# Layer 1 of a two-layer kernel: dispatch weights normalised before they are turned, slots made as columns, the token maximum taken across partitions on GpSimd

**Profile.** How to read it: one execution, slowest core, us unless ns; L and a number is a source line. 1 busy time by engine, 2 the same in 40 slices (tenths; PEclk the granted TensorE clock), 3 DMA queues, 4 the chain that set the end, 5 groups by cost and what they waited for, 6 DMA issues and landing times. The chain is left out here.

```text
span 695.9 us, 15001 instructions
## 1 busy us (share of the span) xinstructions
PE 629.3 (90%) x4107; PEld 519.6 (75%) x4108; DVE 467.7 (67%) x1550; ACT 367.2 (53%) x819; POOL 268.9 (39%) x542
## 2 busy tenths in 40 slices
PE   4499999999772999999788999999999999999995
PEld 3388889988661999999535677778777777787773
DVE  4799899998524455545346677777787777877642
ACT  3489888898531444444113554544455545454552
POOL 1434667676545211111244343433444434332201
PEclk9699999999895899999999999999999999999999
DMA  5171122111014777776000000000000000000000
GB/s 147 32 244 47 54 65 72 53 53 55 26 44 143 239 237 233 231 238 208 23 15 9 8 17 16 5 11 15 15 15 15 15 15 8 11 13 8 9 8 15
DMA packets 39170, 46.73 MB, mean 67 GB/s; under 512 B 5152, under 2 KB 30816, under 8 KB 39136
## 3 DMA queue, kind: packets, MB, share of 16 engines
q1 hardware_dynamic: 35232, 39.24, 17.7%
q0 software_dynamic: 3328, 6.82, 3.5%
q10 hardware_dynamic: 576, 0.26, 0.1%
HBM read 34.58 MB, written 7.80 MB: 61 GB/s over the span
## 5 line engine op out<-in xcount | busy, mean ns | idle before, releaser
L450 PE MATMUL banks<-xg_cols,w 128*128 128x128 f32 x624 | 78.4, 280 | 0.3 <-ACT xg_cols L484 0.3
L450 PEld LDWEIGHTS banks<-xg_cols,w 128*128 128x128 f32 x624 | 75.0, 197 | 0.6 <-issue 0.6
L477 ACT ACTIVATE gate<-banks,b_cols 128x128 f32<-128x128 f32 x156 | 44.5, 368 | 58.2 <-PE banks L450 58.2
L509 DVE SCALAR_TENSOR_TENSOR hidden<-banks,b_cols,gate 128x128 f32<-128x128 f32 x156 | 44.2, 345 | 44.9 <-ACT gate L477 35.4
L1529 PE MATMUL banks<-ffn_w,act_cols 128*128 128x128 f32 x512 | 66.2, 278 | 0.7 <-ACT act_cols L1680 0.7
L1529 PEld LDWEIGHTS banks<-ffn_w,act_cols 128*128 128x128 f32 x512 | 60.6, 192 | 7.9 <-issue 6.4
L1523 PE MATMUL banks<-slots_cols,ffn_w 128*128 128x512 f32 x128 | 64.1, 606 | 0.8 <-ACT slots_cols L1695 0.8
L535 POOL DMA_DIRECT2D xg<-sorted_x x40 | 21.8, 546 | 80.9 <-PE banks L459 62.6
L1680 ACT ACTIVATE act_cols<-banks 128x512 f32<-128x512 f32 x64 | 38.2, 597 | 28.0 <-PE banks L1523 28.0
L1746 POOL TENSOR_TENSOR rstd_b<-mean_var_b,eps 128x2 f32<-128x2 f32 x16 | 3.1, 195 | 105.5 <-DVE mean_var_b L1815 105.5
L634 PE MATMUL banks<-h_cols,cm_Wk_now 128*128 128x256 f32 x128 | 40.6, 399 | 2.5 <-ACT h_cols L834 1.8
(11 more groups left out here) (246 smaller groups left out, 1591.3 us busy)
## 6 DMA issues: line engine op xcount, KB each, us to landing
w<-w_dram SPq DMA_DIRECT2D x39, 512.0 KB, 4.2
xg<-sorted_x POOLq DMA_DIRECT2D x40, 64.0 KB, 3.8
sorted_y<-y_rows SPq DMA_DIRECT2D x39, 64.0 KB, 3.1
x_in_rows<-x_dram SPq DMA_DIRECT2D x16, 128.0 KB, 2.2
x_res<-x_dram SPq DMA_DIRECT2D x16, 128.0 KB, 2.3
xa<-normed SPq DMA_DIRECT2D x16, 128.0 KB, 2.2
out_dram<-final SPq DMA_DIRECT2D x16, 128.0 KB, 1.8
stage<-normed SPq DMA_DIRECT2D x14, 128.0 KB, 2.1
```

Of the source, the lines that this page charges most:

```text
L450: last = pe.matmul(bank(u, k, c * P, (c + 1) * P), w1[parity][u][:, lo:lo + P], xg_cols[u][:, :], start=True, stop=True)
L477: act.activation(gate[u][:, c, :], bank(u, 2, c * P, (c + 1) * P), ACT.Sigmoid, bias=b1_cols[:, bass.ds(e1 * GC + XC + c, 1)]).then_inc(ga ...
L509: last = dve.scalar_tensor_tensor(hidden[u][:, c, :], bank(u, 1, c * P, (c + 1) * P), b1_cols[:, bass.ds(e1 * GC + c, 1)], gate[u][:, c, : ...
```

**Old kernel.**

- time, median of 3 runs: 699.93 us (698.56 to 700.29)
- profiled execution, first to last instruction: 695.9 us
- busy over the span: PE, DVE, ACT, POOL: 90%, 67%, 53%, 39%
- mean granted clock of TensorE: 0.965
- a full step of layer 1, from one turn of xn (503.62 us) to the next (523.18 us): 19.56 us
- turn of the slot maxima on PE, of the token maxima on PE: 0.22 us, 0.22 us
- a slot_logits copy (128x256) with its maximum on DVE, four a step: 0.42 us each
- the chain that ended last: PE 38%, DVE 8%, issue 2%

**Reference program.**

```python
# per sequence: x [256, 128], slot_embeds [512, 128]
xn = rms_norm(x, gamma_x)
se = rms_norm(slot_embeds, gamma_slot)
logits = xn @ se.T                          # [256 tokens, 512 slots]
dispatch = softmax(logits, axis=tokens)     # a sum over the tokens for each slot
slots = dispatch.T @ xn                     # [512, 128]
h = gelu(slots @ w1)                        # [512, 512]
processed = h @ w2                          # [512, 128]
combine = softmax(logits, axis=slots)       # a sum over the slots for each token
out = combine @ processed
x = layernorm(x + out)
```

**Patch.** The logits stay slot by slot until both softmaxes are normalised or exponentiated. VectorE reduces them twice in PSUM, once over the tokens for the slot maxima and once over the four chunks for each token. ScalarE takes the dispatch exponentials with the slot maximum as its bias and the sum accumulated beside it, VectorE divides, and TensorE turns the finished weights; ScalarE copies them out of PSUM. The slots are then two matmuls of 512 columns with xn standing, and come out as columns. For the combine weights GpSimd takes the maximum over the 128 partitions (partition_all_reduce, 128x256), VectorE subtracts it from the logits on the way to SBUF, and ScalarE exponentiates in SBUF. The mix of the sequence before now stands ahead of the slots matmuls on TensorE. Buffer, semaphore and constant bookkeeping is left out below.

```diff
...
         pe.wait_ge(S["xn_ready"][uf], nf * NT + NT)
-        if b:
-            pe.wait_ge(S["slots_n_ready"][ub], nb + 1)
-        turn(banks[:, 4, :], xn, uf, "xn_turned")
+        turn(banks[:, 5, :], xn, uf, "xn_turned")
     if a:
...
         last.then_inc(S["qk_ready"][ua], 1)
-    if b:
-        pe.wait_ge(S["slots_n_ready"][ub], nb + 1)
-        for s in range(SC):
-            last = pe.transpose(banks[:, 6, s * P:(s + 1) * P], slots_n[ub][:, s, :], ident)
-        last.then_inc(S["slots_turned"][ub], 1)
     if f:
...
         if b:
-            pe.wait_ge(S["combine_ready"][ub], nb + 1)
+            pe.wait_ge(S["below_token_peak"][ub], nb + 1)
         for s in range(SC):
             last = pe.matmul(by_slot(s), slot_cols[:, s * P:(s + 1) * P], xn_cols[uf][:, :],
-                             start=(s % 2 == 0), stop=False, skip_group_check=True)
-            if s % 2:
-                last.then_inc(S["by_slot_ready"][uf], 1)
+                             start=True, stop=True)
+        last.then_inc(S["by_slot_ready"][uf], 1)
     if b:
...
         pe.wait_ge(mix_read, nb * 2 + ub + 1)
-        hidden_chunks((0, 1))
-    if f:
-        keep_busy(1)
-        pe.wait_ge(S["slot_peak_ready"][uf], nf * 2 + uf + 1)
-        pe.transpose(peak_turned[0:SC, :], slot_peak[uf][:, :], ident_bf[:, :]
-                     ).then_inc(S["slot_peak_turned"][uf], 1)
-    if b:
-        hidden_chunks((2,))
+        hidden_chunks((0, 1, 2))
     if a:
-        keep_busy(2 if f else 4)
+        keep_busy(3 if f else 4)
         pe.wait_ge(S["q_rows_ready"][ua], na * NT + NT)
...
         last.then_inc(S["att_ready"][ua], 1)
-    if f:
-        pe.wait_ge(S["slot_shift_ready"][uf], nf * 2 + uf + 1)
-        pe.wait_ge(S["slot_logits_ready"][uf], nf * SC + SC)
-        for j in range(NT):
-            for s in range(SC):
-                last = pe.matmul(banks[:, 4 + j, s * P:(s + 1) * P],
-                                 slot_logits[uf][:, s, j * P:(j + 1) * P], ident,
-                                 is_transpose=True, start=(s == 0), stop=False,
-                                 skip_group_check=True)
-        last.then_inc(S["by_token_ready"][uf], 1)
     if b:
...
         last.then_inc(S["wout_ready"][ua], 1)
-    if f:
-        pe.wait_ge(S["token_peak_ready"][uf], nf + 1)
-        for j in range(NT):
-            last = pe.matmul(banks[:, 4 + j, :], ones_bf[0:SC, :],
-                             slot_shift[uf][:, :, :].rearrange("c s p -> c (s p)"),
-                             start=False, stop=True, skip_group_check=True)
-        last.then_inc(S["by_token_shifted"][uf], 1)
     if b:
         process((2, 3)).then_inc(S["proc_ready"][ub], 1)
+    if f:
+        pe.wait_ge(S["shares_ready"][uf], nf * 2 + 2)
+        for j in range(NT):
+            for s in range(SC):
+                last = pe.transpose(banks[:, 4 + j, s * P:(s + 1) * P],
+                                    slot_exps[uf][:, s, j * P:(j + 1) * P], ident)
+        last.then_inc(S["shares_turned"][uf], 1)
     ue, ne = at(2)
...
         turn(banks[:, 0, :], xb, ue, "xb_turned")
-    if f:
-        if a:
-            pe.wait_ge(wout_read, na * 2 + ua + 2)
-        else:
-            pe.wait_ge(wout_read, SEQ + 1)
-        pe.transpose(token_turned[0:NT, :], token_peak[uf][:, :], ident_bf[:, :]
-                     ).then_inc(S["token_peak_turned"][uf], 1)
-        pe.wait_ge(S["dispatch_ready"][uf], nf * NT + NT)
-        for s in range(SC):
-            dst = banks[:, 4 + s // 2, P + (s % 2) * N129:P + (s % 2 + 1) * N129]
-            for j in range(NT):
-                last = pe.matmul(dst, dispatch[uf][:, j, s * P:(s + 1) * P], xn[uf][:, j, :],
-                                 start=(j == 0), stop=(j == NT - 1))
-        last.then_inc(S["slots_ready"][uf], 1)
-        pe.wait_ge(S["token_shift_ready"][uf], nf + 1)
-        shift = token_shift[uf][:, :, :].rearrange("c j p -> c (j p)")
-        for s in range(SC):
-            last = pe.matmul(by_slot(s), ones_bf[0:NT, :], shift,
-                             start=False, stop=True, skip_group_check=True)
-        last.then_inc(S["by_slot_shifted"][uf], 1)
     if b:
         pe.wait_ge(S["processed_ready"][ub], nb + 1)
+        pe.wait_ge(S["combine_ready"][ub], nb + 1)
         for j in range(NT):
...
         last.then_inc(S["mix_ready"][ub], 1)
+    if f:
+        pe.wait_ge(S["dispatch_ready"][uf], nf * NT + NT)
+        for j in range(NT):
+            last = pe.matmul(banks[:, 4, :], xn[uf][:, j, :], dispatch[uf][:, j, :],
+                             start=(j == 0), stop=(j == NT - 1))
+        last.then_inc(S["slots_ready"][uf], 1)
...
+    def slot_exponentials(chunks):
+        act.wait_ge(S["slot_peak_ready"][uf], nf * 2 + uf + 1)
+        act.wait_ge(S["chunk_peak_ready"][uf], nf * 2 + uf + 1)
+        for s in chunks:
+            act.activation(slot_exps[uf][:, s, :], by_slot(s), ACT.Exp,
+                           bias=slot_peak[uf][:, s:s + 1], accum_out=slot_sums[uf][:, s:s + 1]
+                           ).then_inc(S["slot_exps_ready"][uf], 1)
     if f:
         act.wait_ge(S["xn_turned"][uf], nf * 2 + uf + 1)
-        act.activation(xn_cols[uf][:, :], banks[:, 4, 0:T], ACT.Identity, scale=gx_col[:, 0:1]
+        act.activation(xn_cols[uf][:, :], banks[:, 5, 0:T], ACT.Identity, scale=gx_col[:, 0:1]
                        ).then_inc(S["xn_cols_ready"][uf], 1)
...
     if b:
-        act.wait_ge(S["slots_turned"][ub], nb + 1)
-        act.activation(slots_cols[ub][:, :], banks[:, 6, :], ACT.Identity, scale=gx_col[:, 0:1]
-                       ).then_inc(S["slots_cols_ready"][ub], 1)
         gelus((0, 1, 2))
     if a:
         act.wait_ge(S["q_turned"][ua], na * 2 + ua + 1)
...
         gelus((3,))
+    if f:
+        slot_exponentials((0, 1))
     if a:
...
     if f:
-        act.wait_ge(S["by_token_shifted"][uf], nf + 1)
+        slot_exponentials((2, 3))
+        act.wait_ge(S["shares_turned"][uf], nf * 2 + uf + 1)
         for j in range(NT):
-            act.activation(dispatch[uf][:, j, :], banks[:, 4 + j, :], ACT.Exp
+            act.activation(dispatch[uf][:, j, :], banks[:, 4 + j, :], ACT.Copy
                            ).then_inc(S["dispatch_ready"][uf], 1)
...
     if f:
-        act.wait_ge(S["by_slot_shifted"][uf], nf + 1)
-        act.activation(combine[uf][:, :, :].rearrange("p (b c) t -> p b (c t)", b=2), LT, ACT.Exp
+        act.wait_ge(S["below_token_peak"][uf], nf + 1)
+        act.activation(combine[uf][:, :, :], combine[uf][:, :, :], ACT.Exp
                        ).then_inc(S["combine_ready"][uf], 1)
+        act.wait_ge(S["slots_ready"][uf], nf + 1)
+        act.activation(slots_cols[uf][:, :], banks[:, 4, :], ACT.Identity, scale=gx_col[:, 0:1]
+                       ).then_inc(S["slots_cols_ready"][uf], 1)
...
         u, n = at(0)
+        settle(pool, S["chunk_peak_ready"][u], n * 2 + u + 1, pool_passed)
+        pool.partition_all_reduce(token_peak[u][:, :], chunk_peak[u][:, :], P, bass.bass_isa.ReduceOp.max
+                                  ).then_inc(S["token_peak_ready"][u], 1)
         pool.wait_ge(S["xc_ready"][u], n * NT + NT)
...
     ca = Chain(dve, vec_a[ua], na, 7)
-    cf = Chain(dve, vec_f[uf], nf, 1)
+    cf = Chain(dve, vec_f[uf], nf, 2)
     cb = Chain(dve, vec_b[ub], nb, 5)
...
     ce = Chain(dve, vec_e[ue], ne, 3)
+    def normalised_shares(half):
+        chunks = slice(2 * half, 2 * half + 2)
+        dve.wait_ge(S["slot_exps_ready"][uf], nf * SC + 2 * half + 2)
+        cf.step(dve.reciprocal(slot_inv[uf][:, chunks], slot_sums[uf][:, chunks]))
+        cf.wait()
+        dve.tensor_tensor(slot_exps[uf][:, chunks, :], slot_exps[uf][:, chunks, :],
+                          slot_inv[uf][:, chunks].unsqueeze(2).to_broadcast([P, 2, T]), ALU.mult
+                          ).then_inc(S["shares_ready"][uf], 1)
     if "G" in parts:
...
     if f:
-        for s in range(SC):
-            dve.wait_ge(S["by_slot_ready"][uf], nf * 2 + s // 2 + 1)
-            dve.tensor_scalar(slot_logits[uf][:, s, :], by_slot(s), 1.0, -3e38, ALU.mult, ALU.max,
-                              accum_out=slot_top[uf][:, s:s + 1]).then_inc(S["slot_logits_ready"][uf], 1)
-        dve.wait_ge(S["slot_logits_ready"][uf], nf * SC + SC)
-        dve.tensor_scalar(slot_peak[uf][:, :], slot_top[uf][:, :], -1.0, None, ALU.mult
+        dve.wait_ge(S["by_slot_ready"][uf], nf + 1)
+        dve.tensor_reduce(slot_peak[uf][:, :].rearrange("p (b c) -> p b c", b=2),
+                          LT.rearrange("p b (c t) -> p b c t", t=T), AX, ALU.max, negate=True
                           ).then_inc(S["slot_peak_ready"][uf], 1)
...
     if f:
-        dve.wait_ge(S["slot_peak_turned"][uf], nf * 2 + uf + 1)
-        dve.tensor_tensor(slot_shift[uf][:, :, :],
-                          consts[0:SC, C_DIAG:C_DIAG + SC].unsqueeze(2).to_broadcast([SC, SC, P]),
-                          peak_turned[0:SC, :].unsqueeze(1).to_broadcast([SC, SC, P]),
```

(52 more changed lines are left out.)

**Forecast.** TensorE would stop being the limit; the exponentials, VectorE's order and GpSimd's maximum would make a step of 20.6 to 23.5 us. At 1.5 us over the old step and some fifteen steps, 22 us more: 722 us, range 690 to 775.

**After the run.** New time over old: 1.260, so slower.

The changed kernel took 880.6 us (median of 4 runs, 878.07 to 882.69) against 699.24 us for the kernel before on the same chip: a ratio of 1.260, 95% interval 1.257 to 1.262. The profiled execution spans 879.6 us. The forecast was 722 us with a range of 690 to 775: the direction was right, the size was far off.

The account below looks back on a forecast made before the run.

Parts of the forecast that it names:

- I estimate 5 to 8 us: GpSimd: the maximum over partitions, which had no row, takes 5 to 8 us, making a step of 20.6 to 23.5 us.
- Its own rule: Step length: 20.6 us, plus one for one whatever GpSimd's maximum takes beyond some 5 us.
- mix and slots at full clock: End of TensorE's step: the mix waits for processed and takes 1.95 us, then slots take 1.9 us.
- a delay of rstd_e and of everything behind it: GpSimd's order: a maximum beyond some 5 us delays rstd of stage E, xb and everything after, one for one.
- TensorE's five pieces come off: TensorE: slot turn, two shift additions and two turns of maxima go, about 2.2 us a step; alone, about 17.4 us.
- The exponentials behind the last gelu: ScalarE and VectorE: table load, exponentials and divisions put processed's copy near 16.8 us, a step of about 20.6 us.
- The way it could have been faster: Maximum under 4 us, VectorE's queue 2 us ahead: TensorE stays the limit, sixteen steps save 1.5 us each, 676 us; faster 0.25.

**Why the direction was right and the time wrong.**

**The main cause, which the prediction missed.** The change puts one partition maximum a step between plain operations on GpSimd. Each time GpSimd pays a fixed price for going over to the reduction and back, around a record of 1.29 us: it sat idle 6.8 us on average ahead of the reduction (6.0 us where the reduction waited for no input) and 7.1 us ahead of the plain operation that followed. The reciprocal root for the next sequence's norm (rstd_e) stands behind it in GpSimd's fixed order, VectorE's xb (the normalised sequence) behind that, and behind xb stand the sums, the copy of processed (the experts' output) and the mix on TensorE. With the reduction replaced by a plain operation of the same shape and all else kept the kernel took 723.85 us instead of 880.6; with the reduction alone added to the kernel before, its result unread, it took 870.57 us instead of 699.4. The first comparison gives it 157 us of the 181 us, and the second 171 us. Some of that reaches the end through TensorE's clock, which fell while TensorE waited: the records of the mix and the slots matmuls over sixteen steps were 94.9 us in the changed kernel, 73.1 us with the plain operation, and 63.0 us where the divisions were left out as well, at a granted clock of 1.00. That the price is a fixed one and does not go with the reduction's work: a second reduction right behind the first added 1.56 us a step with no gap between them, and a quarter of the columns saved 0.36 us a step. What is done inside the idle stretch is not visible in the trace; the configuration instructions at its start, on both sides, are.

The Trainium skill, "GPSIMD Engine Reference", section 2.1 "Instruction dispatch", says that the first call to a freshly loaded kernel pays about 6 us after a MODIFY_POOL_CONFIG, with no visible instruction in the profile. The trace agrees for the way in (6.0 us where no input was waited for). Here the configuration instructions and the idle time stand in every step, and the way back costs another 7.1 us.

**"I estimate 5 to 8 us" for the maximum over partitions.** This is the step that failed: with the fixed price in it the term was 15.0 us. The forecast said that no row had its price, put a narrow number on it all the same, and in its sum took 1.5 us over the old step, a maximum of some 5.5 us, near the low end of its own estimate. In a step in the middle of the layer of the changed kernel GpSimd's last gather ended at 595.46 us, just as the chunk maxima were ready, and its next plain operation began at 610.45 us: 15.0 us. Its own rule, a step of 20.6 us and whatever GpSimd takes beyond some 5 us added one for one, gives 20.6 + 10.0 = 30.6 us with the measured stretch; 31.8 us was measured. The forecast also counted mix and slots at full clock; their records were 2.0 us a step longer (94.9 us against 63.0 us over sixteen), which is more than the 1.2 us that this sum leaves open. The mechanism, a delay of rstd_e and of everything behind it, was right, and the unpriced term carried the result. A range that ended at 775 us did not allow for it.

**TensorE's five pieces come off, and it stops being the limit.** Right. The turn of the slots, two shift additions and two turns of maxima were counted at 2.2 us a step. Without the divisions and with a plain GpSimd operation TensorE was busy for 17.66 us a step where it had been busy for 19.43 us before, 1.8 us less; it came close to setting the step again, at 18.46 us against 19.63 us, and the kernel took 681.88 us. In the change as made nothing of it reaches the end.

**The exponentials behind the last gelu, and VectorE's order behind them, make a step of about 20.6 us.** Right, and a little short: with a plain addition in place of the reduction the step was 21.39 us. In the step looked at, the last gelu ended 8.5 us into it (8.4 by the forecast), the copy of processed at 17.6 us (16.8 forecast). Two things that the forecast did not count are in the trace: xb waited 0.89 us for rstd_e, and in some of the steps the mix and the slots ran at a lowered clock, so that the six steps from 515.92 to 648.14 us took 22.9, 21.0, 21.3, 22.7, 21.3 and 23.0 us. How the 0.8 us that the average step is longer than forecast divides between them was not tested. With the divisions left out the kernel took 681.88 us instead of 723.85 us. These 42 us are more than the 24 us that the reduction does not explain: the kernel without reduction and divisions is 17 us faster than the kernel before (698.64 us on the same chip), so the divisions and the wait for them cost the 24 us and hid those 17 us as well. The Trainium skill, "ScalarE: Activation LUTs", section "What ACT_TABLE_LOAD costs", gives about 1283 ns for one ACT_TABLE_LOAD; the trace has 1.28 us. The further drain of about 1380 ns that it gives is not seen in this step: the gelu ended at 524.40 us, the load began at 524.42 us and the first exponential at 525.71 us.

**The way it could have been faster.** The forecast's way to 676 us needed a maximum under 4 us and VectorE's queue 2 us ahead of the count. In the change neither held: the maximum held GpSimd for 15.0 us, and VectorE copied processed 0.8 us later than counted even with a plain addition in its place. With that plain addition (0.75 us) and without the divisions the copy of processed ended 15.1 us into the step, 1.7 us ahead of the count, and the kernel took 681.88 us.

**What to carry to other kernels.**

On GpSimd, price a library operation such as a partition reduction by the gaps around it, not by its record: here some 13 us of idle time (6.0 and 7.1) for 1.3 us of work, each time that it stood between plain operations. Put such operations together, or keep them out of a loop whose other GpSimd work feeds the next stage; here a turn of the token maxima (0.22 us) and four small bf16 matmuls (0.61 us) on TensorE, with a diagonal of 0.40 us on VectorE between them, had done the same job. (VectorE's reduction of 128x1024 ahead of either, 1.19 us before and 1.22 us after, is needed both ways.) And when one term of a forecast has no row, its uncertainty is the uncertainty of the whole: widen the range or price it first.

**What the runs showed of the hardware that was not expected.**

- GpSimd's price for one reduction between plain operations: 6.0 us of idle time ahead of it (sixteen reductions without an input to wait for) and 7.1 us behind it (sixteen in the changed kernel). It did not go with the width (6.9 and 7.2 us on average with 64 columns, 6.8 and 7.1 us with 256) and was paid once for two reductions in a row. The reductions themselves took 1.08 to 1.57 us for 128x256, and 0.54 to 0.99 us for 128x64.
- TensorE's granted clock fell while it waited: 0.83 over 31 us of the changed kernel (a mean between the two levels, 1.2 and 2.4 GHz) against 1.00 over a step before. In a wait of 10 us it went from 1.00 to 0.50, the lower level; TensorE then did 0.7 us of turning, waited 1.24 us more, and did the mix in 3.53 us, at 0.53, instead of 2.05 us. So a longer wait also made the work behind it longer.
- VectorE and GpSimd slowed each other: GpSimd's 128x2 add took 0.75 us while VectorE divided (529.00 us, in the kernel with the plain operation) and 0.18 us where VectorE was idle (611.14 us, in the changed kernel). VectorE's last two scalings of a sequence took 1.45 us beside GpSimd's two 128x256 additions in the kernel with the plain operation, and 0.59 us in the changed kernel, where GpSimd was idle.
